# Two-part image kernel on eight cores: centring matrix loaded first, two sequence loads issued later, the key's remainder on GpSimd, the second image's convolution ahead of the second scan tile

## Chip, cores and metric

The kernel runs on one Trainium2 chip, on all 8 cores (two dies of four). The batch has 16 images; each core computes 2 of them, with no traffic between cores, so all cores run the same instructions. The metric is the device time in microseconds of the slowest core. Before the change it is 372.16 us, the median of 3 runs (371.47 to 372.21).

## The reference, cut to what matters

```
x = x + conv_part(group_norm(x))          # "first half"
x = x + attention_part(group_norm(x))     # "second half"

conv_part:   three branches (x, x flipped in width, x flipped in height), each:
   h  = conv3x3(x) + bias                 # 96 -> 32 channels
   xn = layer_norm(h over channels)       # a sequence of 1024 positions
   y  = mamba(xn) + skip * xn             # state-space scan, 64 inner channels x 16 states
 concat -> layer_norm -> 96x96 projection

mamba:  x, z = in_proj(u);  x = silu(causal conv of 4 taps);  dt, B, C = x_proj(x)
        dt = softplus(dt_proj(dt))
        h_t = exp(dt_t * A) * h_(t-1) + dt_t * x_t * B_t ;  y_t = sum_s h_t C_t
        (y + x * D) * silu(z) -> out_proj

attention_part: q, k, v from a 96 x 288 projection; three branches of neighbourhood
   attention (windows 3, 5, 7 with dilations 1, 2, 3, two heads of 16) with relative
   position biases; softmax; times v; 96x96 projection
```

## The kernel before, in words

The kernel is a program written per engine. The function `schedule()` builds one list of work items and copies it to the five engines (`pe` = TensorE, `act` = ScalarE, `dve` = VectorE, `pool` = GpSimd, `sp` = SyncE, which only issues DMAs). Each engine walks its list in order and runs the items that it has code for; semaphores tie the engines together. `put` appends items, `at(slot, ...)` hangs items beside a slot of the scan, one slot later on all engines but TensorE unless `lag=0` is given.

Start: the weights are loaded, the convolution taps are turned (`center_taps`, L944: nine small matmuls that multiply the taps by the 32x32 centring matrix `center`, a block of the tensor `consts`), group statistics of image 0 are taken (`stats`, L1453 and L1456), averaged over groups by a matmul (`gmean`, L970), and the normalized image is written with padding. `warm` items (L951) are matmuls on zeros. All of TensorE's work stands behind one wait for the whole of `consts` (1 DMA, 384 KB, L1229).

Convolution: `("conv", I, h, a, b)` is taps a to b of half h of image I, one tap being 96x512 fp32 (L990). `var` (L1001), `xhat` (L1535) and `flip` turn a convolved half into normalized sequences `xseq`. Image 0 is convolved before the scan starts, image 1 in pieces beside it.

Scan: 2 images x 3 branches give 6 sequences U, each of 8 tiles of 128 rows (8 channels x 16 states) by 1024 positions, 48 tiles T in all. Per tile: `decay` (L929 for the first three tiles, then L1087) spreads dt over the states into PSUM; ScalarE takes the exponential (L1227); `input` (L929, then L1067) spreads dt*x; VectorE multiplies by B (`tile`, L1593) and scans (L1600); GpSimd multiplies by C (L1749); `sum` (L1104) adds over states. For tile T on VectorE the multiplication stands ahead of the scan of tile T-1. dt and dt*x of a sequence are split into bf16 parts, and SyncE moves them into `stack` by 4 DMAs (`("stack", U)`, L889). B and C go through HBM (`bc_store` L893, `bc_load` L901). From the third sequence on, the input projections `in_z`, `in_x` (L1033) read `xn4`, which SyncE fills by one DMA of 512 KB (`("xn4", U)`, L869). SyncE is in order too: an item behind a waiting one waits.

Between the halves: q and k of image 0 (f = 0 is q, f = 1 is k) are split into three bf16 parts: `ahi` on ScalarE, `arest` (L789), `amid` on ScalarE, `alo` (L793). Remainders of k are taken by VectorE into the buffer `sq`, those of q by GpSimd into `rest`. `qk_load` (L915) moves each part to its places, 12 DMAs of 192 KB per image, and the first `score` matmul (L1171) waits for all 12. `sq` is also what `center` on ScalarE writes for image 1, behind a wait for `alo` of k. Then come 50 attention pairs with the rest of image 1's work beside them.

## Time and profile before

The profiled execution took 373.38 us; its slowest core is core 3 with a span of 371.6 us from its first to its last instruction (1.8 us lie around it). The other cores' spans are 366.5 to 370.6 us.

| engine | busy us | share of the span | instructions |
|---|---|---|---|
| PE (TensorE matmul) | 297.5 | 80% | 1507 |
| DVE (VectorE) | 282.7 | 76% | 526 |
| ACT (ScalarE) | 212.3 | 57% | 450 |
| POOL (GpSimd) | 195.4 | 53% | 182 |

How to read it: no engine is busy throughout, because the stages have different limits. The first 59 us are the setup and the convolution of image 0; from 59 to 270 us the 48 tiles are scanned; from 286 us on the attention pairs run.
### The profile page before, as it was taken

How to read it: one execution, taken by the hardware profiler on the slowest of the kernel's cores; microseconds unless marked ns; L12 is line 12 of the kernel's file. 1: busy time of each engine (PE TensorE's matmuls, PEld its weight loads, DVE VectorE, ACT ScalarE, POOL GpSimd, SP SyncE). 2: the span in 40 equal slices, each digit the busy share in tenths (PEclk: the TensorE clock that was granted, in tenths of full speed). 3: DMA queues.
4: the chain of work that ended last, by engine and by line, in shares of the span. 5: the costliest groups of instructions: out<-in, count | busy, mean ns of one | idle time of the engine just before them, and what ended most of it. 6: DMA issues, size and time to landing. Idle time of an engine off the chain costs nothing.

```text
span 371.6 us, 4802 instructions; the slowest of 8 cores (366.5 to 371.6 us)
## 1 busy us (share of the span) xinstructions
PE 297.5 (80%) x1507; PEld 120.3 (32%) x1507; DVE 282.7 (76%) x526; ACT 212.3 (57%) x450; POOL 195.4 (53%) x182
## 2 busy tenths in 40 slices
PE   2999999977676777975768687579887999997884
PEld 2534223312110111111111021112226956975652
DVE  3513257886799959999999999999954567688983
ACT  1111576448676537567277355248443798888881
POOL 1200003563668946885687487579551573754650
PEclk9999999997865856789698898857997589999999
DMA  7877521763032711640250026000487009900101
GB/s 188 167 52 86 99 40 43 162 156 85 0 56 53 163 54 14 136 120 0 63 133 18 2 73 140 0 0 1 64 111 81 0 2 128 130 4 2 44 1 44
DMA packets 16251, 25.22 MB, mean 68 GB/s; under 512 B 3006, under 2 KB 10384, under 8 KB 16226
## 3 DMA queue, kind: packets, MB, share of 16 engines
q1 hardware_dynamic: 16082, 24.52, 35.9%
q10 hardware_dynamic: 144, 0.39, 0.4%
q8 instruction: 12, 0.20, 0.3%
q14 instruction: 13, 0.11, 0.1%
HBM read 11.92 MB, written 3.57 MB: 42 GB/s over the span
## 4 chain that ended last, share of the span: by engine, by line
PE 43%; DVE 24%; issue 16%; ACT 8%; DMA 7%; SPq 0%; ACTq 0%; DVEq 0%; POOL 0%
DVE hs L1600 9%; PE psum L990 9%; DVE hs L1593 5%; PE psum L1191 3%; PE psum L1146 3%; PE psum L1155 3%; PE psum L1214 3%; DMA qk_st<-parts 3%; PE psum L1087 2%; DMA stack<-part 2%; PE psum L1104 2%; PE psum L1013 2%; DVE stack L1644 2%; PE psum L1171 2%; ACT early L1227 2%
## 5 line engine op out<-in xcount | busy, mean ns | idle before, releaser
L1749 POOL TENSOR_TENSOR hs<-hs,arena 128x1024 f32<-128x1024 f32 x47 | 111.3, 2368 | 64.5 <-DVE hs L1600 24.5
L1600 DVE TENSOR_TENSOR_SCAN hs<-psum,hs 128x1024 f32<-128x1024 f32 x48 | 109.3, 2277 | 1.5 <-ACT psum L1227 1.5
L1227 ACT ACTIVATE psum<-psum,a_col 128x1024 f32<-128x1024 f32 x48 | 52.1, 1085 | 71.8 <-PE psum L1087 67.8
L1593 DVE TENSOR_TENSOR hs<-psum,arena 128x1024 f32<-128x1024 f32 x48 | 58.1, 1211 | 17.0 <-PE psum L1067 11.3
L1776 POOL TENSOR_TENSOR stack<-stack,rden 128x384 f32<-128x384 f32 (+4 forms) x50 | 34.8, 698 | 35.7 <-DVE rden L1651 35.5
L1087 PE MATMUL psum<-stack,pick_dt 96*128 96x512 bf16 x90 | 34.9, 478 | 22.2 <-DVE hs L1600 22.2
L1227 ACT ACTIVATE stack<-stack,mx 128x192 f32<-128x192 f32 (+4 forms) x100 | 41.2, 415 | 12.5 <-DVE mx L1644 12.4
L1067 PE MATMUL psum<-stack,pick_dt 96*128 96x512 bf16 x90 | 34.7, 476 | 12.6 <-DVE hs L1593 10.3
L1104 PE MATMUL psum<-hs,consts 128*32 128x512 f32 x192 | 35.2, 819 | 0.2
L990 PE MATMUL psum<-early 96*96 96x512 f32 x72 | 35.0, 626 | 0.0
L1644 DVE CUSTOM_DVE_ANT_0 stack<-psum,bias 128x192 f32<-128x192 f32 (+4 forms) x100 | 27.2, 309 | 8.5 <-PE psum L1171 8.0
L1191 PE MATMUL psum<-consts,stack 128*96 128x128 f32 (+4 forms) x164 | 27.5, 284 | 1.7 <-POOL stack L1776 0.7
L747 DVE COPY xz<-psum 96x512 f32<-96x512 f32 (+1 forms) x32 | 21.7, 678 | 6.1 <-PE psum L1191 6.0
L1087 PEld LDWEIGHTS psum<-stack,pick_dt 96*128 96x128 bf16 x90 | 6.9, 105 | 57.1 <-DVE hs L1600 37.9
L1067 PEld LDWEIGHTS psum<-stack,pick_dt 96*128 96x128 bf16 x90 | 6.7, 106 | 53.4 <-DVE hs L1593 26.6
L802 POOL TENSOR_TENSOR hs<-hs,part 128x512 f32<-128x512 f32 x1 | 1.2, 1156 | 42.6 <-ACT part L1227 42.6
L1191 PEld LDWEIGHTS psum<-consts,stack 128*96 128x96 f32 (+4 forms) x164 | 18.6, 136 | 3.9 <-issue 1.9
L1155 PE MATMUL psum<-wts,early 96*80 96x32 f32 (+4 forms) x164 | 18.7, 271 | 0.8 <-ACT xseq L1227 0.7
L1227 ACT ACTIVATION_READ_ACCUMULATOR stack<-stack,mx 128x1 f32 (+3 forms) x100 | 18.9, 189 | 0.0
L1155 PEld LDWEIGHTS psum<-wts,early 96*80 96x80 f32 (+4 forms) x164 | 18.1, 193 | 2.2 <-issue 0.9
L990 PEld LDWEIGHTS psum<-early 96*96 96x96 f32 x72 | 11.6, 171 | 20.2 <-issue 20.0
L1227 ACT ACTIVATE part<-arena 128x512 bf16<-128x512 f32 x20 | 12.0, 624 | 6.6 <-DVE arena L1571 5.0
(187 smaller groups left out, 487.4 us busy)
## 6 DMA issues: line engine op xcount, KB each, us to landing
arena<-bc_scratch SPq DMA_DIRECT2D x10, 512.0 KB
stack<-part SPq DMA_DIRECT2D x24, 192.0 KB, 3.1
qk_st<-parts SPq DMA_DIRECT2D x12, 192.0 KB, 6.5
hs<-parts SPq DMA_DIRECT2D x12, 192.0 KB, 6.2
xn<-xseq SPq DMA_DIRECT2D x4, 512.0 KB, 6.9
xin<-in_x SPq DMA_DIRECT2D x2, 384.0 KB, 8.8
out<-xin SPq DMA_DIRECT2D x4, 192.0 KB, 2.2
plane_scratch<-plane_scratch SPq DMA_DIRECT2D x2, 332.8 KB
```

The costliest lines, as they stand in the source:

```text
L990: i = nc.tensor.matmul(conv_ps[I][h][0:C, :], conv_w[:, tap, :], xpad[:, I, y0 + h * H // 2:y0 + (h + 1) * H // 2, x0:x0 + W], start=tap = ...
L1067: i = nc.tensor.matmul(dx_ps[:, columns(h)], pick_dt[:, t // 2, :], stack[:, v, 1, 2 * h + t % 2, :], start=True, stop=True)
L1087: i = nc.tensor.matmul(dt_ps[T % 2][:, columns(h)], pick_dt[:, t // 2, :], stack[:, U % 2, 0, 2 * h + t % 2, :], start=True, stop=True)
L1104: i = nc.tensor.matmul(y_ps[o:o + CB, :], sum_states[:, m, :], hs[:, (U * TILES + 2 * m + g) % RING, columns(h)], start=m == 0, stop=m == ...
L1155: m = nc.tensor.matmul(front[0:nk, index * CB:(index + 1) * CB], positions(xg[:, br, :], br, i, c), v_w[:, br, :], start=True, stop=True)
L1191: m = nc.tensor.transpose(pt_ps[0:nk, bank(I, p), o:o + nq], sc[0:nq, ring(I, p), h, at:at + nk], ident[0:nq, 0:nq])
L1227: return nc.scalar.activation(out, in_, func, **k)
L1593: tt(hs[:, T % RING, :], dx_ps, bc[:, v, 0, :], ALU.mult).then_inc(u_done, 1)
L1600: nc.vector.tensor_tensor_scan(state, dt_ps[T % 2], state, 0.0, ALU.mult, ALU.add).then_inc(scan_done, 1)
L1644: nc.vector.tensor_tensor_reduce(sc[0:nq, r, h, 0:nk], s_ps[0:nq, bank(I, p), h * SEG:h * SEG + nk], bias(br, i, h), -1.0, 3e38, ALU.add, ...
L1749: tt(state, state, bc[:, v, 1, :], ALU.mult).then_inc(hc_done, 1)
L1776: tt(e, e, rden[0:nq, r, :].rearrange("p (h o) -> p h o", o=1).to_broadcast([nq, HEADS, nk]), ALU.mult).then_inc(norm_done, 1)
```

## The change

Five edits:

- `consts` is loaded by three DMAs, the 32x32 block `center` first. `center_taps` waits for that block alone; `gmean` and GpSimd's `select` wait for the other two. The first `warm` item has 4 matmuls where it had 6.
- Image 1's convolution: taps 1 to 8 of its first half and the first 4 of its second half stand ahead of the second tile's `input`, the last 5 right behind it. Before, they were spread over the slots up to tile 4. Its `var` and `xhat` items move up with it.
- Image 1's `flip` items are 2 slots up, and the `xn4` load of sequence 3 goes with them (slot 8 to 6).
- The `xn4` loads of sequences 4 and 5 go later: slot 12 to 14 and 18 to 22.
- `arest` and `alo` of k run on GpSimd (buffer `sq` as before), those of q on VectorE. For image 0 the key's `arest` and `amid` stand ahead of the last scan; `alo` of k and the loads follow in a new order.

```
-    put(("center_taps",), ("warm", 6), ("stats", 0), ("gmean", 0), ...
+    put(("center_taps",), ("warm", 4), ("stats", 0), ("gmean", 0), ...
-        ("bc", 0, 1), ("bc", 1), conv(1, 0, 1, 4), ("bc", 0, 2), ("bc", 0, 3), ("decay", 0, 0), ("input", 0, 0), conv(1, 0, 4, 6), on=("pe",))
+        ("bc", 0, 1), ("bc", 1), conv(1, 0, 1, 9), ("bc", 0, 2), ("bc", 0, 3), ("decay", 0, 0), ("input", 0, 0), conv(1, 1, 0, 4), on=("pe",))
-        ("hi", 0, 1), on=("act",))
+        ("hi", 0, 1), conv(1, 0, 1, 9), on=("act",))
-            at((8, 12, 18)[n - 3], ("xn4", n), lag=0)
+            at((6, 14, 22)[n - 3], ("xn4", n), lag=0)
-    at(0, conv(1, 0, 6, 9))
-    at(2, ("var", 1, 0))
-    at(4, ("xhat", 1, 0), lag=0)
-    for n in range(3):
-        at(1 + n, conv(1, 1, 3 * n, 3 * n + 3))
+    at(0, conv(1, 1, 4, 9))
+    at(1, ("var", 1, 0))
+    at(3, ("xhat", 1, 0), lag=0)
-    at(5, ("var", 1, 1))
-    at(7, ("xhat", 1, 1), lag=0)
+    at(2, ("var", 1, 1))
+    at(4, ("xhat", 1, 1), lag=0)
-        at(8 + br, ("flip", 1, br, None), lag=0)
+        at(6 + br, ("flip", 1, br, None), lag=0)
-    at(slot(5, 7), ("qk_load", 0, 1, 0), lag=0)
+    at(slot(5, 7), ("qk_load", 0, 1, 0), ("arest", 0, 1), ("amid", 0, 1), lag=0)
-        ("ahi", 0, 0), ("arest", 0, 1), ("arest", 0, 0), ("amid", 0, 1), ("qk_load", 0, 0, 0), ("amid", 0, 0), ("gate", last),
-        ("out", 1, 0), ("out", 1, 1), ("alo", 0, 1), ("alo", 0, 0), ("zero", 1), *(("qk_load", 0, f, m) for m in (1, 2) for f in (1, 0)))
+        ("ahi", 0, 0), ("alo", 0, 1), ("qk_load", 0, 1, 1), ("qk_load", 0, 0, 0), ("gate", last), ("arest", 0, 0), ("amid", 0, 0),
+        ("out", 1, 0), ("out", 1, 1), ("alo", 0, 0), ("zero", 1), ("qk_load", 0, 1, 2), ("qk_load", 0, 0, 1), ("qk_load", 0, 0, 2))
...
-            pe.wait_ge(consts_loaded, 16)
...
+                    pe.wait_ge(center_loaded, 16)
                     pe.wait_ge(conv_loaded, 16)
...
-            act.dma_start(consts[:, :], io["consts"]).then_inc(consts_loaded, 16)
+            act.dma_start(center, io["consts"][CONST_AT["center"]]).then_inc(center_loaded, 16)
+            at = CONST_AT["center"][1]
+            for cols in (slice(at.stop, CONST_COLS), slice(0, at.start)):
+                act.dma_start(consts[:, cols], io["consts"][:, cols]).then_inc(consts_loaded, 16)
...
-                elif name in ("arest", "alo") and item[2]:        # VectorE
+                elif name in ("arest", "alo") and not item[2]:
-                elif name in ("arest", "alo") and not item[2]:    # GpSimd
+                elif name in ("arest", "alo") and item[2]:
```

TensorE around the first tiles. L990 is the convolution (one row counts taps), L929 the spreading matmuls (four for a decay and an input), L1044 the B and C projections, L1001 `var`; the line numbers of the changed kernel are one lower. Before:

```order
L1048 MATMUL psum<-xz,wts 32x512 x2
L990 MATMUL psum<-early 96x512 x3
L1044 MATMUL psum<-xz,qk_st 128x512 x2
L929 MATMUL psum<-hs,qk_st 128x512 x4
L990 MATMUL psum<-early 96x512 x2
L929 MATMUL psum<-hs,qk_st 128x512 x2
L1044 MATMUL psum<-xz,qk_st 128x512
L990 MATMUL psum<-early 96x512 x3
L929 MATMUL psum<-hs,qk_st 128x512 x4
L990 MATMUL psum<-early 96x512 x3
L929 MATMUL psum<-hs,qk_st 128x512 x2
L1067 MATMUL psum<-stack,pick_dt 128x512 x2
```

And now:

```order
L1047 MATMUL psum<-xz,wts 32x512 x2
L989 MATMUL psum<-early 96x512 x8
L1043 MATMUL psum<-xz,qk_st 128x512 x2
L928 MATMUL psum<-hs,qk_st 128x512 x4
L989 MATMUL psum<-early 96x512 x4
L928 MATMUL psum<-hs,qk_st 128x512 x2
L1043 MATMUL psum<-xz,qk_st 128x512
L989 MATMUL psum<-early 96x512 x5
L928 MATMUL psum<-hs,qk_st 128x512 x4
L1000 MATMUL psum<-sq,consts 96x512
L928 MATMUL psum<-hs,qk_st 128x512 x2
L1066 MATMUL psum<-stack,pick_dt 128x512 x2
```

Ahead of the first group of four L929 there are 5 taps more, and ahead of the second group of four 9 more (17 where there were 8).

SyncE around the third sequence. `xn` is the load of a whole sequence, `stack` the four loads of a sequence's parts, `arena` the broadcast of B and C. Before, from sequence 2's B and C on:

```order
L901 DMA arena<-bc_scratch 128x1x1024 x2
L869 DMA xn<-xseq 128x1x1024
L889 DMA stack<-part 96x2x512 x4
L893 DMA bc_scratch<-bc_raw 2x32x512
L869 DMA xn<-xseq 128x1x1024
L901 DMA arena<-bc_scratch 128x1x1024 x2
L889 DMA stack<-part 96x2x512 x4
```

And now:

```order
L900 DMA arena<-bc_scratch 128x1x1024 x2
L888 DMA stack<-part 96x2x512 x4
L868 DMA xn<-xseq 128x1x1024
L892 DMA bc_scratch<-bc_raw 2x32x512
L900 DMA arena<-bc_scratch 128x1x1024 x2
L888 DMA stack<-part 96x2x512 x4
L868 DMA xn<-xseq 128x1x1024
```

Each sequence load now stands behind the parts' loads of the sequence before.

ScalarE at the end of the scan (`parts<-early` is `ahi`, `parts<-sq` and `parts<-rest` are `amid`, `early<-psum` evacuates q). Before:

```order
L1227 ACTIVATE parts<-early 96x1024
L1227 ACTIVATE psum<-psum,a_col 128x1024
L1227 ACTIVATE early<-psum,q_bias 96x512 x2
L1227 ACTIVATE parts<-early 96x1024
L1227 ACTIVATE parts<-sq 96x1024
L1227 ACTIVATE parts<-rest 96x1024
```

And now:

```order
L1226 ACTIVATE parts<-early 96x1024
L1226 ACTIVATE psum<-psum,a_col 128x1024
L1226 ACTIVATE early<-psum,q_bias 96x512
L1226 ACTIVATE parts<-sq 96x1024
L1226 ACTIVATE early<-psum,q_bias 96x512
L1226 ACTIVATE parts<-early 96x1024
L1226 ACTIVATE parts<-rest 96x1024
```

The middle part of k now stands ahead of the second half of q and of q's high part.

## Rows read from the trace of the kernel before

**Rows 1.** Cores: span and mean granted TensorE clock of each.
```profile
core 3: 371.6 us, clock 0.867
...
core 5: 370.6 us, clock 0.866
```

**Rows 2.** Page, the span in 40 slices: busy tenths of VectorE.
```profile
DVE  3513257886799959999999999999954567688983
```

**Rows 3.** Timeline, core 3, start: start us, us, engine, line, instruction, [idle before <-releaser].
```profile
0.75 0.41 ACTq L1229 DMA_DIRECT2D consts<-in_consts  x1
...
7.27 3.44 PE L944 MATMUL psum<-consts,hs 32*96 32x32 f32 x18 [7.27 <-DMA consts<-in_consts]
...
10.08 0.20 DVE L1456 BATCH_NORM_AGGREGATE small<-bst 96x2 f32<-96x12 f32 x1
...
10.64 2.80 PE L951 MATMUL psum<-ys 96*96 96x512 bf16 x6
...
13.23 0.37 PE L970 MATMUL psum<-small,consts 96*96 96x2 f32 x2
```

**Rows 4.** DMA issues, first 20 us: KB each, us to landing.
```profile
hs<-in_conv_w SPq DMA_DIRECT2D x1, 108.0 KB, 4.1
```

**Rows 5.** Timeline, core 5: the same group mean there.
```profile
11.20 0.37 PE L970 MATMUL psum<-small,consts 96*96 96x2 f32 x2
```

**Rows 6.** Timeline, core 3, TensorE around the first tiles.
```profile
62.67 2.82 PE L990 MATMUL psum<-early 96*96 96x512 f32 x6
...
65.42 1.99 PE L929 MATMUL psum<-hs,qk_st 64*128 64x512 f32 x8
```

**Rows 7.** Timeline, core 3, VectorE: first tile, second scan, two waits.
```profile
59.06 1.22 DVE L1593 TENSOR_TENSOR hs<-psum,arena 128x1024 f32<-128x1024 f32 x1 [2.33 <-PE psum L929]
...
68.60 2.28 DVE L1600 TENSOR_TENSOR_SCAN hs<-psum,hs 128x1024 f32<-128x1024 f32 x1
...
89.15 1.22 DVE L1593 TENSOR_TENSOR hs<-psum,arena 128x1024 f32<-128x1024 f32 x1 [3.03 <-PE psum L1104]
...
95.13 1.22 DVE L1593 TENSOR_TENSOR hs<-psum,arena 128x1024 f32<-128x1024 f32 x1 [2.56 <-PE psum L1067]
```

**Rows 8.** Busy time of VectorE from first tile to ninth scan's end.
```profile
59.06:105.77 46.71, 37.98 (x29) 0.89 0.35 83
```

**Rows 9.** Windows, core 3: PE, PEld, DVE, ACT, POOL busy, clock, DMA share, GB/s.
```profile
86.00:88.00 2.00, 2.00 (x8) 0.45 (x10) 0.12 (x1) 1.37 (x2) 1.74 (x1) 0.50 0.25 57
```

**Rows 10.** Timeline, core 3, the third sequence's first tile (T = 16).
```profile
117.44 0.59 SPq L869 DMA_DIRECT2D xn<-xseq  x1
...
123.69 5.38 SPq L889 DMA_DIRECT2D stack<-part  x4
...
129.79 1.93 PE L1104 MATMUL psum<-hs,consts 128*32 128x512 f32 x8
...
133.83 1.01 PE L1067 MATMUL psum<-stack,pick_dt 96*128 96x512 bf16 x2 [2.12 <-DMA stack<-part]
...
134.94 1.22 DVE L1593 TENSOR_TENSOR hs<-psum,arena 128x1024 f32<-128x1024 f32 x1 [4.63 <-PE psum L1067]
```

**Rows 11.** Timeline, cores 2 and 5: the same tile there.
```profile
131.07 1.23 DVE L1593 TENSOR_TENSOR hs<-psum,arena 128x1024 f32<-128x1024 f32 x1 [1.39 <-PE psum L1067]
...
133.54 1.23 DVE L1593 TENSOR_TENSOR hs<-psum,arena 128x1024 f32<-128x1024 f32 x1 [4.01 <-PE psum L1067]
```

**Rows 12.** Timeline, core 3, from the last scan to the first score.
```profile
267.05 1.23 DVE L1604 TENSOR_TENSOR hs<-hs,arena 128x1024 f32<-128x1024 f32 x1
...
270.04 2.13 POOL L789 TENSOR_TENSOR rest<-early,parts 96x1024 f32<-96x1024 f32 x1 [3.52 <-ACT parts L1227]
...
273.54 3.00 DVE L793 TENSOR_TENSOR parts<-sq,parts 96x1024 bf16<-96x1024 f32 x1
...
286.60 0.77 PE L1171 MATMUL psum<-qk_st 96*128 96x192 bf16 x4 [1.96 <-DMA qk_st<-parts]
```

**Rows 13.** Window, core 3, while the parts of q and k are loaded.
```profile
274.00:277.00 3.00, 2.56 (x6) 0.65 (x4) 2.54 (x1) 0.34 (x1) 2.67 (x4) 1.00 1.08 124
```

More of the change, by code:

```diff
@@ L184, in values @@
         return [[x for step in g for x in (step, ("value", *step[1:3]))[:1 + (step[3] == 7 + (step[2] == 2))]] for g in groups]
-    put(("center_taps",), ("warm", 6), ("stats", 0), ("gmean", 0), ("warm", 2), ("turn_taps",), ("gvar", 0), ("warm", 5), ("gscale", 0), ("apply", 0), ("a_col",), ("stats", 1))
+    put(("center_taps",), ("warm", 4), ("stats", 0), ("gmean", 0), ("warm", 2), ("turn_taps",), ("gvar", 0), ("warm", 5), ("gscale", 0), ("apply", 0), ("a_col",), ("stats", 1))
     put(conv(0, 0, 0, 4), ("conv_bias",), ("gmean", 1), conv(0, 0, 4, 6), ("gvar", 1), ("gscale", 1), ("apply", 1), conv(0, 0, 6, 9))
@@ L546, in program @@
         consts_loaded = sem("consts_loaded")
+        center_loaded = sem("center_loaded")
         w_loaded = sem("w_loaded")
@@ L946, in _ @@
                 elif name == "warm":
-                    if item[1] == 6:
+                    if item[1] == 4:
                         pe.wait_ge(warm_zeroed, 1)
@@ L968, in _ @@
                     I = item[1]
+                    pe.wait_ge(consts_loaded, 16 * 2)
                     pe.wait_ge(mv_done, I + 1)
@@ L1679, in _ @@
                 if name == "select":
-                    pool.wait_ge(consts_loaded, 16)
+                    pool.wait_ge(consts_loaded, 16 * 2)
                     pool.wait_ge(w_loaded, 16)
```

## The prediction

> **What bounds the kernel now.** I read the cores first: the profiled execution took 373.38 us, and its slowest core, core 3, has a span of 371.6, core 5 one of 370.6 [rows 1]. All run the same instructions, so where one is late against another a stall is to be looked for that only some have. Then the page's slices: VectorE is full from about 102 us to the end of the scan and has gaps at 60 to 102 us [rows 2]. From tile 8 on, whatever delays VectorE delays the end one for one; before that a delay can be taken up by its gaps. Ahead of the first tile TensorE is the path, and between scan and attention it is a row of DMAs. So the change has four places on the path, which I take in order of time, in the clock of the old trace.
>
> **Start.** TensorE begins at 7.27, when `consts` has landed (issued 0.75), takes 3.44 for the taps and 2.80 for six warm matmuls, and so reaches the group mean at 13.23, though VectorE had the statistics at 10.08 + 0.20 = 10.28 [rows 3]. The conv weights landed 4.1 after their issue at 0.75, at 4.9 [rows 4]. The 4 KB of `center` are small beside these 108 KB and issued at the same moment; I take them as there by then. Between 0 and the 6.5 us that all of `consts` took, the row of 4.1 is the nearest, as the same kind of load. Then taps from 4.9 to 8.3, four warm matmuls of 0.43 (2.80 over six, less the pipeline's tail) to 10.1, and the group mean at 10.35: 2.9 earlier. The rest of `consts` is issued some 0.9 later behind `center` and is needed at 10.35; landed at 7.27 + 0.9 = 8.2 it is covered by the warm matmuls. On core 5 the group mean is at 11.20 [rows 5], so it gains only 11.20 - 10.0 = 1.2. Bounds for core 3: 0.9 (consts or the image lands 2 us later than here) to 2.9. Whether TensorE's upper clock comes earlier by the same time is open: with it staying at 1.2 GHz up to the old moment, half of the gain would go. Value: **-2.9**.
>
> **First tiles.** One tap costs 2.82/3, some 0.86 from start to start [rows 6]. Ahead of the first decay stand 5 more, so the first multiplication goes from 59.06 to 63.4; ahead of the third tile's input (the pair of L929 at 65.42) stand 9 more: 9 x 0.86 = 7.7, so the second scan goes from 68.60 to 76.3 [rows 6, 7]. Is that made up? VectorE is busy 37.98 of the 46.71 us from the first tile to the end of the ninth scan, idle 8.7 [rows 8]. Now it idles 4.3 ahead of the first tile, and has two multiplications, one remainder, one scan and three softplus steps (1.14 + 0.68 + 2.2 + 1.15 + 2.1 = 7.3) for the 11.7 us up to 75.1: 4.4 idle. That is 8.7 again. From 75.1 on nothing of the convolution stands between tiles, and the waits of 3.03 at 89.15 and 2.56 at 95.13 [rows 7], where TensorE was behind convolution, `var` and `in_x`, go. What is late next is ScalarE: `in_x` with its two table loads and the exponential of tile 6 still lie on one row, and TensorE's `var` of the second half waits for ScalarE to have read that of the first, some 4 us with a decay behind it. I count 0.7 for that, which takes away the 0.7 by which VectorE alone would come out ahead (75.1 + 29.9 of work left = 105.0 against 105.77). Removing convolution also leaves TensorE sparse earlier: its granted clock was 0.50, the 1.2 GHz level, at 86 to 88 us already [rows 9]. At 1.2 GHz `var`, `in_z`, `in_x` on that row cost 0.86 more each, at most 1.5 of it on the path: I add 0.5. Value **+0.5**; bounds -1.0 (neither wait) and +7.7 (nothing made up).
>
> The Trainium skill (TensorE: Matmul & The Clock Gate, Why this matters for your kernels) says to leave no long gap between bursts of matmuls since the clock falls back to half; by that rule the sparser stretch is cold throughout, +1.5 here, and this is part of the slower rival below. The trace agrees in kind, with 0.50 at 86 us.
>
> **Third sequence.** SyncE issued a 512 KB sequence load at 117.44, ahead of the four part loads at 123.69, whose issue took 5.38. Tile 16's input stood ready behind the sum (129.79 + 1.93 = 131.7) and waited 2.12 for the DMA, up to 133.83; VectorE stood 4.63 idle [rows 10]. Now the sequence load goes behind the parts. Input at 131.7, VectorE at 132.8 for 134.94: 2.1 earlier, and no part of that can be taken up later, as VectorE is full. On core 2 the same wait is 1.39 and on core 5 4.01 [rows 11], so the bounds are 0 (the B and C broadcast, 1 MB, is what delays) and 4.63 - 1.39 = 3.2. Its follower is TensorE's sum itself. Value **-2.1**. The moved load has its first reader 5 slots later; at some 3.4 us a slot that covers the 9 us that the slowest load here took. The load of sequence 5 and the flips two slots up sit under the full VectorE: 0 each; if a flip held up an exponential it would cost its own 1.2.
>
> **Scan to attention.** The first score waits for all 12 loads, last one landed at about 286.4 [rows 12]. Nine of them follow one another from about 270, with the DMA engines' share at 1.08 [rows 13]: that row of DMAs is the bound, not the splitting. It starts when the first part is ready: before, q's high part, which GpSimd awaited up to 270.04. Now the key's remainder: GpSimd was idle 3.52 ahead of that, so it is free at 266.5, takes 2.13 [rows 12], and ScalarE takes about half of that for the middle part, so 269.8. Gain 0.2. Beside it, GpSimd's remainder starts ahead of VectorE's last product (267.05, two SBUF operands). The nearest row is the pair where VectorE's L793 took 3.00 beside GpSimd's, and ran about 1.1 of it after GpSimd ended [rows 12]; so the last product ends 1.6 later, at 269.9. Behind it stand sum, gate and `out`. That row had been held by `sq` until 276.54 and is now free of it; it still comes out 1.1 earlier, and TensorE waits for DMAs anyway. Value **-0.2**, bounds +1.6 (the stall comes through) and -2.0 (TensorE's whole wait of 1.96 ahead of the score goes).
>
> The Trainium skill (SBUF — State Buffer, Who interferes with whom) states that a VectorE operation with two SBUF inputs blocks for the whole of a GpSimd operation that reads SBUF and began first; this speaks against the move and would give the same 1.6 of stall. No row here has L1604 beside GpSimd.
>
> **Sum** on core 3: -2.9 + 0.5 - 2.1 - 0.2 = -4.7, span 366.9. Core 5: 370.6 - 1.2 + 0.5 - (4.01 - 1.39) - 0.2 = 367.1, now the slowest. With the 1.8 around the span 368.9, that is 4.5 under the profiled 373.38. That execution lies 1.2 above the median of 372.16, which by the same difference gives 367.7; since part of that 1.2 may be core 3's stall, which is counted already, I take the middle: **368.2 us**.
>
> **Rivals.**
> - *Half a gain.* The stall at tile 16 comes from the broadcast, or the start's gain is lost to the slow clock or to the image landing late. For: the other cores have both smaller already, and only the slowest core counts. Against: the 512 KB are the only load that the fourth sequence's parts do not have in front. 368.2 + 2.1 = 370.3.
> - *More than this.* The gaps of VectorE go wholly and the attention starts 2 us earlier: 368.2 - 1.0 - 1.8 = 365.4. Against it: DMA share 1.08 while the parts load.
> - *Slower: the convolution in front is not made up.* Place: tiles 1 to 7. The second scan starts 7.7 late; the price decides by how much of it the later waits give back. At all of it, 0; at the 3.03 + 2.56 of the two waits alone, 2.1 remain, and with a cold TensorE and a stall or two on ScalarE's row 4.8 or more would make it slower than before: 368.2 + 5.3 = 373.5. For it: the clock at 86 us; against it: ScalarE and TensorE have under 80% to do there.
>
> **How the numbers follow.** My forecast 0.55, half a gain 0.2, more 0.12, slower 0.13. Within 0.2% of 372.16 (371.4 to 372.9, what a measurement of this kernel can't tell from no change) falls a tail of the second and a third of the last. Faster 0.82, same 0.08, slower 0.10. The range holds 366.0 from the side of the gains and reaches to 371.9 into the half gain and the edge of the slower one.
>
> **What would show it.** After the change: L944 starts near 5 and L970 near 10.3; the first multiplication falls later against L970 by 4.3, the second scan by 7.7, the ninth by under 1.5; no wait over 1.5 ahead of L1593 between tiles 3 and 8; the wait on `stack` at tile 16 is gone and VectorE's idle time there is 1.3 to 2.6; the loads of parts start 0.2 earlier against the last scan and the score starts with them. It would be wrong if VectorE still waits over 2 us for TensorE or ScalarE after the third tile, if `consts` becomes what L970 waits for, or if the part loads of the third sequence still take over 6 us.

## The result and the profile after

The changed kernel is slower: 374.58 us (median of 11 runs, 372.31 to 377.8) against 372.16 us (median of 11 runs of the kernel before, 370.26 to 374.99). Ratio 1.0061, 95% interval 1.0033 to 1.0088. The prediction said 368.2 us, 366.0 to 371.9: wrong in size and in sign. (The ratios here and below leave out executions in which one die ran disturbed, while the medians of the experiments count them.)

Line numbers of the changed kernel: scan L1603, multiplication ahead of it L1596, group mean L969, convolution L989, variance L1000, part loads L888. The page after, with the answer to [rows 2] in it (`PEclk` is the granted clock of TensorE by slice, in tenths):

```profile
span 372.6 us, 4801 instructions; the slowest of 8 cores (369.1 to 372.6 us)
...
DVE  4424155595999979999999999999744465886883
...
PEclk9999999965965886996685969757995599996999
```

The clock line of the page before:

```profile
PEclk9999999997865856789698898857997589999999
```

Both are of the slowest core of their execution. In the ninth and tenth slices, 75 to 93 us, the clock reads 6 and 5 where it read 9 and 7. These are the tiles from which the convolution was moved away.

To see where the time went I laid the eight cores of both profiles beside each other, by the start of an instruction that both have (means over the cores, us):

| stretch | before | after | difference |
|---|---|---|---|
| start to the group mean | 11.98 | 10.25 | -1.73 |
| to the first scan | 48.27 | 52.34 | +4.07 |
| first to ninth scan | 42.20 | 41.34 | -0.86 |
| ninth to 17th scan (third sequence begins) | 34.05 | 33.15 | -0.90 |
| 17th to last scan | 124.52 | 124.70 | +0.18 |
| last scan to the first score | 21.84 | 21.35 | -0.49 |
| 50 score matmuls of image 0, to the first of image 1 | 42.74 | 43.53 | +0.79 |
| from there to the end | 40.34 | 41.41 | +1.07 |
| sum | 365.94 | 368.07 | +2.13 |

The sum is that of the single profiled executions and agrees with the 2.4 us between the medians. Two places hold most of the miss: the convolution in front, which gives back 0.86 of its 4.07, and the attention (the last two rows), which the prediction had left alone.

**Start.** Timeline of core 3, after, the answer to [rows 3], and behind it the three loads of the constants from the table of DMA issues (KB, us to landing):

```profile
0.74 0.43 ACTq L1229 DMA_DIRECT2D consts<-in_consts  x1
1.21 0.92 ACTq L1232 DMA_DIRECT2D consts<-in_consts  x2
...
3.48 3.44 PE L942 MATMUL psum<-consts,hs 32*96 32x32 f32 x18 [3.48 <-DMA consts<-in_consts]
...
8.60 0.20 DVE L1459 BATCH_NORM_AGGREGATE small<-bst 96x2 f32<-96x12 f32 x1
...
11.47 0.48 PE L969 MATMUL psum<-small,consts 96*96 96x2 f32 x2 [2.68 <-DMA consts<-in_consts]
```

```profile
consts<-in_consts ACTq DMA_DIRECT2D x1, 304.0 KB, 6.2
...
consts<-in_consts ACTq DMA_DIRECT2D x1, 64.0 KB, 9.7
...
consts<-in_consts ACTq DMA_DIRECT2D x1, 4.0 KB, 2.7
```

The taps start at 3.48 for 7.27, and the statistics are there at 8.8, but the group mean waits 2.68 us for the last load, 64 KB issued last and landed after 9.7 us. Seven of eight cores wait so, 0.44 to 3.00 us; core 5 has its group mean at 11.58 for 11.20 [rows 5].

**First tiles.** VectorE on core 3 after (timeline), the answer to [rows 7]:

```profile
62.06 1.22 DVE L1596 TENSOR_TENSOR hs<-psum,arena 128x1024 f32<-128x1024 f32 x1 [6.62 <-PE psum L928]
63.21 0.68 DVE L801 TENSOR_TENSOR hs<-hs,part 128x512 f32<-128x512 f32 x1
...
75.04 2.28 DVE L1603 TENSOR_TENSOR_SCAN hs<-psum,hs 128x1024 f32<-128x1024 f32 x1
...
93.97 1.22 DVE L1596 TENSOR_TENSOR hs<-psum,arena 128x1024 f32<-128x1024 f32 x1 [3.61 <-PE psum L1103]
```

From 73.90 to 90.3 VectorE is full, as predicted, and then it waits 3.61 us for TensorE. TensorE of the same core, by timeline and then by windows (columns: length, busy time of PE, PEld, DVE, ACT, POOL, granted clock, DMA share, GB/s), the answer to [rows 9]:

```profile
79.19 1.10 PE L1000 MATMUL psum<-sq,consts 96*96 96x512 f32 x2 [2.71 <-ACT sq L1226]
...
82.50 1.98 PE L1032 MATMUL psum<-xn,wts 128*64 128x512 f32 x4 [0.19 <-ACT sq L1226]
...
88.17 1.98 PE L1032 MATMUL psum<-xn,in_xw 128*64 128x512 f32 x4 [1.88 <-ACT xz L1226]
...
91.89 1.94 PE L1103 MATMUL psum<-hs,consts 128*32 128x512 f32 x8
```

```profile
76.00:80.00 4.00, 1.29 (x4) 0.34 (x3) 4.00 (x3) 3.45 (x5) 1.96 (x1) 1.00 0.76 156
80.00:92.00 12.00, 9.38 (x25) 1.79 (x27) 10.33 (x10) 5.81 (x8) 9.49 (x6) 0.53 0.30 83
```

With the convolution gone from between the tiles TensorE does 1.29 us of work in 76 to 80 us, and from 80 to 92 us its granted clock is 0.53, in effect the 1.2 GHz level. The two inputs of the third sequence take 1.98 us each and the sum 1.94; at 2.4 GHz they take 1.08 and 1.06 (`f2_hot` below). Before the clock fell, TensorE of this core had stood idle for 2.71 us, waiting for ScalarE ahead of the variance at 79.19. On the mean of the cores the clock of 80 to 90 us fell from 0.80 to 0.52.

**Tile 16.** Timeline of core 3 after, the answer to [rows 10]:

```profile
125.25 2.65 SPq L888 DMA_DIRECT2D stack<-part  x4
128.00 0.59 SPq L868 DMA_DIRECT2D xn<-xseq  x1
...
133.27 1.23 DVE L1596 TENSOR_TENSOR hs<-psum,arena 128x1024 f32<-128x1024 f32 x1 [1.41 <-PE psum L1066]
```

The issue of the part loads takes 2.65 for 5.38, the wait for `stack` is gone, and VectorE waits 1.41 for 4.63.

**Scan to attention and image 0's pairs.** Timeline of core 3 after, the answer to [rows 12]; the last two rows stand among image 0's scores:

```profile
263.45 2.12 POOL L788 TENSOR_TENSOR sq<-early,parts 96x1024 f32<-96x1024 f32 x1
...
264.37 2.29 DVE L1607 TENSOR_TENSOR hs<-hs,arena 128x1024 f32<-128x1024 f32 x1
...
283.39 0.77 PE L1170 MATMUL psum<-qk_st 96*128 96x192 bf16 x4 [1.55 <-DMA qk_st<-parts]
...
311.67 1.21 DVE L788 TENSOR_TENSOR rest<-early,parts 96x1024 f32<-96x1024 f32 x1
...
320.51 0.34 PE L1170 MATMUL psum<-qk_st 96*128 96x192 bf16 x2 [0.22 <-DVE mx L1647]
```

VectorE's last product takes 2.29 us for 1.23: it ends 1.09 us after GpSimd's remainder (265.57). The Trainium skill (SBUF — State Buffer, Who interferes with whom) says that such an operation is blocked while GpSimd holds the shared port; by that rule it gets going only at 265.57. The trace agrees: from there to its end are 1.09 us, and alone it takes 1.23. As predicted this costs the end nothing. What was not predicted is the row at 311.67. The choice of engine is one line for both images, so in the middle of image 0's pairs VectorE now subtracts for q of image 1 (311.67 and 316.01, 1.21 us each), between masks that TensorE and ScalarE wait for.

### The profile page after: what moved, and what is told of

Its sections match the earlier page's. It is cut to its first block, busy times and chain, and to the rows that moved or that the text cites. A ratio compares the mean times of both kernels' runs of the same rounds, so it can differ in the third digit from the quotient of the medians.

```text
span 372.6 us, 4801 instructions; the slowest of 8 cores (369.1 to 372.6 us)
## 1 busy us (share of the span) xinstructions
PE 301.9 (81%) x1505; PEld 121.6 (33%) x1505; DVE 281.5 (76%) x526; ACT 212.5 (57%) x450; POOL 196.8 (53%) x182
## 3 DMA queue, kind: packets, MB, share of 16 engines
q1 hardware_dynamic: 16082, 24.52, 34.5%
## 4 chain that ended last, share of the span: by engine, by line
PE 39%; DVE 25%; issue 17%; ACT 8%; DMA 8%; ACTq 0%; DVEq 0%; SPq 0%; POOL 0%
DVE hs L1603 10%; PE psum L989 9%; DVE hs L1596 5%; DMA qk_st<-parts 3%; PE psum L1103 3%; PE psum L1086 3%; PE psum L1190 3%; PE psum L1145 2%; DMA consts<-in_consts 2%; PE psum L1213 2%; PE psum L1012 2%; DVE stack L1647 2%; PE psum L1066 2%; ACT stack L1226 2%; DMA stack<-part 2%
## 5 line engine op out<-in xcount | busy, mean ns | idle before, releaser
L1603 DVE TENSOR_TENSOR_SCAN hs<-psum,hs 128x1024 f32<-128x1024 f32 x48 | 109.4, 2279 | 1.0 <-ACT psum L1226 1.0
L1596 DVE TENSOR_TENSOR hs<-psum,arena 128x1024 f32<-128x1024 f32 x48 | 58.2, 1213 | 19.0 <-PE psum L928 10.2
L1779 POOL TENSOR_TENSOR stack<-stack,rden 128x384 f32<-128x384 f32 (+4 forms) x50 | 36.4, 728 | 37.0 <-DVE rden L1654 36.7
L1086 PE MATMUL psum<-stack,pick_dt 96*128 96x512 bf16 x90 | 35.4, 484 | 24.5 <-DVE hs L1603 24.5
L1226 ACT ACTIVATE stack<-stack,mx 128x192 f32<-128x192 f32 (+4 forms) x100 | 41.2, 415 | 13.4 <-DVE mx L1647 13.4
L1066 PE MATMUL psum<-stack,pick_dt 96*128 96x512 bf16 x90 | 35.3, 483 | 10.8 <-DVE hs L1596 8.6
L1103 PE MATMUL psum<-hs,consts 128*32 128x512 f32 x192 | 34.4, 797 | 0.4 <-DVE hs L1607 0.3
L989 PE MATMUL psum<-early 96*96 96x512 f32 x72 | 34.0, 620 | 0.0
L989 PEld LDWEIGHTS psum<-early 96*96 96x96 f32 x72 | 11.8, 171 | 19.4 <-issue 19.3
```

Of the source, the lines that this page charges most:

```text
L989: i = nc.tensor.matmul(conv_ps[I][h][0:C, :], conv_w[:, tap, :], xpad[:, I, y0 + h * H // 2:y0 + (h + 1) * H // 2, x0:x0 + W], start=tap = ...
L1066: i = nc.tensor.matmul(dx_ps[:, columns(h)], pick_dt[:, t // 2, :], stack[:, v, 1, 2 * h + t % 2, :], start=True, stop=True)
L1086: i = nc.tensor.matmul(dt_ps[T % 2][:, columns(h)], pick_dt[:, t // 2, :], stack[:, U % 2, 0, 2 * h + t % 2, :], start=True, stop=True)
L1103: i = nc.tensor.matmul(y_ps[o:o + CB, :], sum_states[:, m, :], hs[:, (U * TILES + 2 * m + g) % RING, columns(h)], start=m == 0, stop=m == ...
L1226: return nc.scalar.activation(out, in_, func, **k)
L1596: tt(hs[:, T % RING, :], dx_ps, bc[:, v, 0, :], ALU.mult).then_inc(u_done, 1)
```

## Experiments

"Before" is always the kernel before, timed beside it on the same chip. Theory A through the first four: each part of the change has its own effect, and the sum is what was measured.

### One part at a time

`e1_start` has the start only, `e2_conv` the convolution only, `e3_load` the places of the sequence loads only (that of sequence 3 goes from slot 8 to 6 here too), `e4_key` the key's remainder only; each diff is its share of the diff above. The lines that name them:

```
e1  ("warm", 6) -> ("warm", 4);  act.dma_start(center, ...); two more loads of consts
e2  conv(1, 0, 1, 4) -> conv(1, 0, 1, 9);  conv(1, 0, 4, 6) -> conv(1, 1, 0, 4);  var, xhat, flips up
e3  (8, 12, 18)[n - 3] -> (6, 14, 22)[n - 3]
e4  ("arest", 0, 1), ("amid", 0, 1) behind the first qk_load;  item[2] <-> not item[2]
```

> The kernel before with only the start changed: the centring matrix loaded ahead of the other constants, which follow in two loads, and four warm matmuls for six. Theory A (each part has its own effect, as the two traces read): the group mean waits for the later loads of the constants on most cores, as in the changed kernel (mean over cores 10.25 us against 11.98, but core 5 at 11.58 against 11.20), and the tiles follow it: time lower by 0.5 to 1.7 us, about -1.0. Rival B (the start decides nothing, since TensorE's clock or the image's load sets the first tile): first scan at the same moment as before, mean over cores 60.2 +- 0.3, and no change of the time (within 0.5 us). Rival C: the slowest core is one that loses by the split loads: +0.4.

> The kernel before with only image 1's convolution ahead of the second tile, its variances two or three slots up and its flips up to two slots up. Theory A (the convolution in front is made up only in part, since TensorE falls to its lower clock behind it): against the group mean the first scan comes 4.0 later (48.3 to 52.3), first to ninth scan takes 41.3 for 42.2, the granted clock from 80 to 90 us is 0.50 to 0.56 on all cores, and the time goes up by 2.5 to 3.2 us. Rival B (the gaps of VectorE take it up, as was predicted, and the changed kernel lost its time in the attention): under +1.0.

> The kernel before with only the two sequence loads moved (from slots 8, 12, 18 to 6, 14, 22). Theory A (the load ahead of the third sequence's part loads is what tile 16 waits for): ninth to seventeenth scan takes 33.15 for 34.05 on the mean of the cores, and on core 3 some 3 less; the slowest core gains 1 to 2: -0.9 to -2.0 us. Rival B (core 3's wait was a matter of one execution, and the slowest core of another execution has it not): -0.9 or less.

> The kernel before with only the key's remainders on GpSimd, the query's on VectorE, and the new order of the parts and their loads ahead of the first image's attention. Theory A (both images swap engines, and for the second image VectorE's two subtractions of the query now lie between masks that TensorE waits for): first score 0.5 earlier against the last scan, the first image's 50 pairs take 43.5 for 42.7, and the second image's 0 to 3 more by how often TensorE falls to its lower clock there: +0.3 to +2.0 us. Rival B (the longer attention in the changed kernel came from the times at which its earlier parts ended, not from the swap): -0.2 to -0.5, with 42.7 for the first image.

| run | median us (before 373.98) | ratio, 95% interval | what moved, mean over cores |
|---|---|---|---|
| start | 371.68 | 0.9961 (0.9916 to 1.0005) | group mean 10.21, first scan 58.67 |
| convolution | 375.09 | 1.0063 (1.0019 to 1.0108) | group mean to first scan 51.67, first to ninth scan 41.07, granted clock of 80 to 90 us 0.50 to 0.67 |
| sequence loads | 372.80 | 0.9987 (0.9949 to 1.0024) | ninth to 17th scan 33.21 |
| key's remainder | 374.46 | 1.0022 (0.9976 to 1.0067) | last scan to score 21.68, image 0's pairs 43.64 |

In the three runs without the new start the group mean stood at 11.25, 11.29 and 11.70, so 11.4 is a better measure of before than the 11.98 of one execution; the start gains 1.2. The convolution costs as much as the whole change does, though its first scan came 3.4 us later and not 4.0, and its clock fell to 0.50 to 0.56 on two cores and not on all. The four ratios multiplied give 1.0033, which their intervals don't tell from the 1.0061 of the whole change. The start, the loads and the key's remainder can't be told from nothing by their times alone: the rivals that expected no change are inside the intervals. Only the traces speak against them, with the first scan at 58.67, with 33.21 where theory A gave 33.15, and with 43.64 where it gave 43.5. Of the 0.5 us that the first score was to come earlier, the key's part shows 0.16.

### Is it TensorE's clock behind the convolution?

`f1_hot` and `f2_hot` are the convolution's part plus matmuls on zeros in TensorE's idle time, 7 and 29 of them; nobody reads the result. `f3_var` puts the variances, their use and the flips back.

```
+                elif name == "hot":
+                    pe.wait_ge(conv_copied, 2)
+                    for n in range(item[1]):
+                        nc.tensor.matmul(y_ps[0:C, :], warm[0:C, 0:C], warm[0:C, :], start=True, stop=True)
f1: ("hot", 4) ahead of ("var", 1, 1), ("hot", 3) ahead of ("in_x", 2)
f2: 12 and 12, and ("hot", 5) ahead of ("in_z", 2)
f3: conv as in e2; at(2, var 1 0), at(4, xhat 1 0), at(5, var 1 1), at(7, xhat 1 1), flips at 8 + br
```

> The kernel before with image 1's convolution ahead of the second tile (as in the run of that part alone) and, beside it, seven matmuls on zeros whose result nobody reads: four ahead of the second variance of image 1 and three ahead of the third sequence's input for x, both in stretches where TensorE had nothing to do. Theory A (the convolution in front is not made up because TensorE then runs at 1.2 GHz from 80 to 92 us, and the matmuls and hand-overs between it and ScalarE grow by some 3 us ahead of the seventh tile): the granted clock from 80 to 90 rises above 0.8, VectorE's wait of 3.61 us ahead of that tile falls under 1.2, first to ninth scan takes 38.5 to 39.5 for 41.07, and the time is within 0.6 us of the kernel before. Rival B (the hand-overs of the front banks cost it, whatever the clock): the clock rises, but the wait stays over 2.5 and the time 2.0 to 2.8 above. Rival C (seven matmuls don't hold the clock): clock 0.5 to 0.65, nothing else changes, or the time is up by another 0.5.

> Image 1's convolution ahead of the second tile, but its two variances, their use and the flips in the slots of the kernel before. Rival B (the second variance stands in front of two decays and of the third sequence's input for z, and waits 2.71 us for ScalarE): without it there the input for z starts at 78 to 80 for 82.5, that for x some 3 sooner, the wait ahead of the seventh tile is under 1.5, first to ninth scan 39 to 40: +0.3 to +1.2 us against before. Theory A (the clock): it falls as well, the two inputs take 1.98 each, and since the variances come later between decays the waits are the same in sum: 40.5 to 42, +2.0 to +3.0 us.

> Image 1's convolution ahead of the second tile, as in the run of that part alone, and beside it 29 matmuls on zeros whose result nobody reads (some 0.22 us each): 12 ahead of the second variance, 5 ahead of the third sequence's input for z, 12 ahead of that for x. They fill the idle time of TensorE in 75 to 88 us, which seven of them did not. Theory A (it is TensorE at 1.2 GHz that stretches the chain ahead of the seventh tile): the granted clock stays at 1.00 up to 92 us, the wait of 3.6 us goes under 1.0, first to ninth scan takes 38 to 39.3 for 41.07, and the time is within 0.6 us of the kernel before. Rival B (the hand-overs between TensorE and ScalarE): the clock stays up but the wait is over 2.5, and the time stays 2.0 to 2.8 above.

Seven did nothing to the time: 376.09 us for 372.71 of before, ratio 1.0065 (1.0026 to 1.0104), which is rival C. But its eight cores differ. Five have a clock of 0.50 to 0.54 from 80 to 92 us, and take 41.2 to 41.6 us from first to ninth scan; three (cores 0, 5 and 7) have 0.72 to 0.81, and take 39.2 to 40.0. The program is the same on all, so this already speaks for the clock. Twenty-nine gave 374.1 for 373.73, ratio 1.0009 (0.9977 to 1.0042). Core 3 of that run: the same window, and from the timeline TensorE's two inputs and VectorE's multiplication of the seventh tile:

```profile
80.00:92.00 12.00, 11.21 (x49) 3.96 (x49) 11.60 (x10) 8.56 (x13) 9.99 (x5) 1.00 0.25 69
```

```profile
81.59 1.08 PE L1038 MATMUL psum<-xn,wts 128*64 128x512 f32 x4
...
86.16 1.08 PE L1038 MATMUL psum<-xn,in_xw 128*64 128x512 f32 x4
...
89.34 1.23 DVE L1598 TENSOR_TENSOR hs<-psum,arena 128x1024 f32<-128x1024 f32 x1 [0.40 <-PE psum L1109]
```

Clock 1.00, inputs 1.08 us, the wait 0.40 for 3.61, and first to ninth scan 38.50 us on every core (41.07 without). So the same order of instructions costs 2.6 us less there when useless work keeps TensorE at 2.4 GHz: theory A. It is this stretch that shows it; of the times alone the intervals, 1.0009 (0.9977 to 1.0042) and 1.0063 (1.0019 to 1.0108), still overlap.

`f3_var` is no clean test of the hand-overs. It was slower still, 378.12 us, ratio 1.0100 (1.0036 to 1.0164, three executions), with 43.59 from first to ninth scan, more than either theory gave. The input for z came not at 78 to 80 us but at 81.77 on core 3, 0.7 earlier than in the changed kernel, since TensorE waited 3.29 us for VectorE ahead of it and not for ScalarE; the late variance then stood in the way at 94.59 at the lower clock (2.02 us for 1.10).

The Trainium skill (TensorE: Matmul & The Clock Gate, Why this matters for your kernels) says to leave no long gap between bursts of matmuls, as the clock falls back. By that rule the convolution between the tiles did a second job. `f2_hot` agrees in kind: with the idle time filled the clock was 1.00 where it had been 0.50 to 0.67.

### The start, mended

`g1_start2` loads the matrix of the group mean by itself too, and the rest in one load that nothing of the statistics waits for.

```
-CONSTS = [("ident", ...), ("center", CB, CB), ("rep_center", ...), ("mean_dir", ...), ("mean_grp", C, C), ...
+CONSTS = [("center", CB, CB), ("mean_grp", C, C), ("ident", ...), ("rep_center", ...), ("mean_dir", ...), ...
+            act.dma_start(center, ...).then_inc(center_loaded, 16)
+            act.dma_start(mean_grp, ...).then_inc(grp_loaded, 16)       # gmean waits for this one
+            act.dma_start(consts[:, cols], ...).then_inc(consts_loaded, 16)   # conv_bias and select wait
```

> The kernel before with the start changed in another way: the centring matrix and the matrix of the group mean stand first among the constants and are loaded by themselves, the rest in one load that only the convolution's bias and later users wait for; four warm matmuls for six. Theory A (in the version with the constants in two later loads it was these that the group mean waited for, and behind them stands only the image): the group mean comes with the image's statistics, mean over cores 8.8 to 9.8 us for 10.2, and the tiles follow: -1.8 to -2.6 us against the kernel before. Rival B (the small loads land no sooner beside the big ones): -1.0 to -1.4, as with the two loads. Rival C (TensorE runs at its lower clock further into the convolution, for it has had less to do before): the group mean early, but the first scan gains under 0.5 more.

370.56 us for 372.71, ratio 0.9932 (0.9902 to 0.9962). The group mean is at 8.35 to 8.58 on all eight cores, the first scan at 56.68 on their mean. Timeline of core 3, and the load of the group mean's matrix from the DMA issues:

```profile
3.26 3.44 PE L945 MATMUL psum<-consts,hs 32*96 32x32 f32 x18 [3.26 <-DMA consts<-in_consts]
6.63 1.94 PE L952 MATMUL psum<-ys 96*96 96x512 bf16 x4
...
7.34 0.20 DVE L1462 BATCH_NORM_AGGREGATE small<-bst 96x2 f32<-96x12 f32 x1
...
8.37 0.37 PE L973 MATMUL psum<-small,consts 96*96 96x2 f32 x2
```

```profile
consts<-in_consts ACTq DMA_DIRECT2D x1, 36.0 KB, 4.9
```

The taps still wait for a load, up to 3.26, but the group mean no longer does; the warm matmuls are now what stands ahead of it. With 3.0 us ahead of the old group mean this is what the prediction had counted on, and the tiles keep it: the stretch to the first scan is 48.23 us for 48.27.

### The tile-16 wait, and the engines image by image

`v1_three` is start, loads and key's remainder, but with the engines swapped for image 0 alone:

```
-                elif name in ("arest", "alo") and item[2]:
+                elif name in ("arest", "alo") and item[1] == item[2]:      # VectorE; GpSimd the others
```

> The changed kernel without the convolution's part, and with the engine swap for the first image alone (GpSimd the key's remainders of image 0, VectorE those of image 1, as before the change). Theory A (the parts add up; the second image's two subtractions on VectorE cost the 0.9 in the first image's attention): the first image's 50 pairs back at 42.75 us for 43.6, first score 0.15 to 0.5 earlier against the last scan, sum -1.2 - 0.55 - 0.15 = -1.9 us. Rival B (the pairs got longer by something else in the new order of the parts): 43.5 stays, -1.0.

Image 0's pairs are back at 42.75 us, so the 0.8 to 0.9 was the swap for image 1, and the first score stands 21.57 behind the last scan for 21.84. But the time, 372.82 for 372.71, ratio 0.9989 (0.9963 to 1.0015), shows less than the sum of -1.9. One thing that can take the rest is seen at tile 16 on its two slowest cores, 4 and 7. VectorE of core 4, and of core 3, which has it not:

```profile
132.99 1.22 DVE L1597 TENSOR_TENSOR hs<-psum,arena 128x1024 f32<-128x1024 f32 x1 [4.81 <-PE psum L1068]
...
131.11 1.23 DVE L1597 TENSOR_TENSOR hs<-psum,arena 128x1024 f32<-128x1024 f32 x1 [1.50 <-PE psum L1068]
```

No DMA is waited for on either. I read the same wait, the granted clock of the 6 us ahead of it and a wait for `stack`, on the eight cores of the profiles of before, after and the twelve runs up to `v3_three` below (wait of VectorE in us, cores in brackets):

| clock ahead | loads in front, waits for `stack` | loads in front, no such wait | loads moved |
|---|---|---|---|
| 1.00 | 1.78 to 3.90, mean 2.84 (25) | 1.30 to 2.36, mean 1.72 (26) | 1.33 to 2.19, mean 1.82 (21) |
| 0.60 to 0.80 | 2.69 to 4.01, mean 3.32 (5) | 2.44 to 2.50 (13) | 2.44 to 2.48 (8) |
| 0.50 to 0.56 | 4.49 to 5.04, mean 4.78 (6) | 4.81 to 4.93 (5) | 4.81 to 4.82 (3) |

Moving the loads takes the wait for `stack` away: it stands on 36 of 80 cores with the loads in front, on none of 32 with them moved. It is worth about 1 us on cores at 2.4 GHz. The waits of 4.8 go with the clock of 0.50 to 0.56, with the load or without. From ninth to 17th scan, the mean of the same profiles is 34.01 us with the loads in front and 33.55 with them moved.

Core 3 of the profile before, at 4.63 us and 0.55, was at the lower clock too. Whether such cores also explain the times of all twelve executions of `v1_three` isn't shown.

### A better place for the taps, and the best versions

In the kernel before, three taps (78.40 to 81.05 on core 3) stand ahead of tile 4's decay while TensorE idles 2.30 us behind tile 5's input. `c1_taps` moves them into that gap; `v2_two` has that and the mended start; `v3_three` the moved sequence loads as well.

```
-    for n in range(3):
+    for n in range(2):
         at(1 + n, conv(1, 1, 3 * n, 3 * n + 3))
+    beside.setdefault(("pe", 4), []).insert(0, conv(1, 1, 6, 9))     # other engines as before
```

> The kernel before with the last three taps of image 1's convolution one slot later on TensorE alone, behind tile 4's decay and tile 5's input and ahead of the third sequence's input for x. Theory A (those taps, 2.7 us, stood in front of a decay and an input for which ScalarE and VectorE waited 3.68 and 1.53 us, while TensorE idled 2.30 right after): both waits go, later ones of 3.03 and 2.56 give back some of it, first to ninth scan 40.0 to 41.2 for 42.1: -0.9 to -2.0 us. Rival B (VectorE's later waits grow by what this one loses, since their chain goes over the third sequence's x): within 0.4 us.

> The kernel before with two changes: the start with the centring matrix and the matrix of the group mean loaded by themselves, and the last three taps of image 1's convolution one slot later. If the parts add up: -0.68 and -0.53%, so -4.5 us (ratio 0.988). If the second is worth less with the first (TensorE's clock falls at another moment then): -2.5 to -3.5.

> The same with the changed kernel's places of the two sequence loads (slots 6, 14, 22) in addition. Theory A (the load ahead of the third sequence's part loads costs the cores that it meets 2 us): another -0.5 to -1.5 us. Rival B (the wait at tile 16 follows TensorE's clock at 126 to 134 us, as on the two cores where it was 4.8 us without that load): within 0.4 us of the version without it, and the wait there 1.4 to 1.6 us where the clock is 1.00 and over 2 where it is not.

`c1_taps`: 371.65 for 372.71, ratio 0.9947 (0.9915 to 0.9979), first to ninth scan 39.07, a larger gain than expected (40.0 to 41.2); the granted clock of 80 to 90 us is 0.86 for 0.80, so what is order and what is clock isn't told apart. `v2_two`: 365.98 for 373.73, ratio 0.9803 (0.9759 to 0.9847), more than the -1.2% of the sum, though its trace has both parts as they were alone (group mean at 8.49, first to ninth scan 39.32); why the time gains more wasn't tried. `v3_three`: 367.1, ratio 0.9822 (0.9772 to 0.9871). The last two overlap: the loads' place shows no gain in the time, which is rival B, and its wait of 4.81 us on one core at clock 0.50 too.

`v2_two` still had VectorE waiting 3.6 to 4.7 us at some 87 us. `v4_skip` takes two instructions that wait for ScalarE out of the way of a decay and an input:

```
-    at(5, ("var", 1, 1));  at(7, ("xhat", 1, 1), lag=0)
+    at(6, ("var", 1, 1));  at(8, ("xhat", 1, 1), lag=0)
+        if T == 6:  put(("skip_x", 0))       # behind the input of tile 7, not ahead
```

> The version with the two small loads first and the last three taps a slot later, and in addition two waits of TensorE for ScalarE's x of the third sequence taken from in front of tile work: the second variance of image 1 one slot later (its use too), and the skip matmuls of the first sequence behind the input of tile 7 instead of ahead of it. Theory A (they stand in front of a decay and an input: TensorE waited 2.79 us at 83.2, and VectorE 3.6 to 4.7 at 87.6): the wait falls under 2.0, first to ninth scan 38.0 to 38.6 for 39.3, and -0.6 to -1.3 us against that version, so -1.9 to -2.4 us more than 361.. in span is not expected. Rival B (the wait comes from the lower clock in 84 to 88 us, 0.57): the wait moves to the next tile and the time stays within 0.4 us of that version.

364.15 for 373.07, ratio 0.9764 (0.9706 to 0.9822), the fastest measured, though its interval overlaps that of `v2_two`. First to ninth scan takes 35.80 us for 39.32, a larger gain than theory A gave (38.0 to 38.6). VectorE does the same 25 instructions there in both, 34.5 us on core 3; its idle time between them fell from 5.85 to 2.74, and the wait of 3.61 at 87.6 us is gone. Window of core 3:

```profile
84.00:88.00 4.00, 2.98 (x14) 0.60 (x6) 3.50 (x3) 2.98 (x5) 3.01 (x3) 1.00 0.00 0
```

Order and clock can't be told apart here, since the clock of 80 to 90 us is 1.00 on all cores (0.79 on the mean in `v2_two`), with no useless matmul.

### Do the causes make up the whole?

`w1_mended` is the changed kernel with the start of `g1_start2`, the 29 matmuls of `f2_hot`, and the engines as in `v1_three`.

> The changed kernel with three things mended: at the start the matrix of the group mean is loaded by itself behind the centring matrix and the rest of the constants in one load; behind the convolution 29 matmuls on zeros, whose result nobody reads, in TensorE's idle time of 75 to 88 us; and the engines of the remainders are swapped for the first image alone. Theory A (the causes found make up the whole miss): the parts' own results add up, -2.5 for the start, +0.1 to +0.4 for the convolution, -0.5 for the sequence loads, -0.2 for the key's remainder: -2.6 to -3.2 us against the kernel before, ratio about 0.992. Group mean at 8.5, first scan 52 after it, first to ninth scan 38.5, 42.75 for the first image's pairs. Rival B (something else in the sum of the parts costs time, such as another fall of the clock later on): -1.5 or less gained, with 38.5 and 42.75 in their places.

370.28 for 373.07, ratio 0.9930 (0.9900 to 0.9961), at the lower end of what theory A gave: group mean at 8.36, first scan 51.5 behind it, first to ninth scan 38.50, last scan to score 21.50. Image 0's pairs take some 42.75 us on seven cores and 44.3 on one, a mean of 42.94. Rival B, under 1.5 us gained, is just inside the interval's end of 1.5. So the change, with its defects mended, is about 2.6 us faster than before, and by the two ratios 1.3% slower than `v2_two`, which leaves convolution between the tiles.

## Why the prediction was wrong, step by step

On the mean of the cores the first tiles missed by 2.7 us, the third sequence by 1.2 or more, the start by 1.7 on core 3's forecast, and image 0's pairs, at nothing in the sum, by 0.8.

- *Start, -2.9 on core 3, -1.2 on core 5*: measured -1.76 and +0.38, on the mean of the cores -1.2 (11.4 to 10.2). The step that failed is "the rest of `consts` ... landed at 7.27 + 0.9 = 8.2 it is covered by the warm matmuls". It took the landing of one load and added the delay of its issue; split in two, the second landed at 11.4, and the taps, which started at 3.48 and not at 4.9, could not help. "`consts` becomes what L970 waits for" stood among the signs of error, and came. Its mechanism is sound where the load is arranged for it (`g1_start2`, -2.5 us).
- *First tiles, the delay*: first multiplication +4.3 against the group mean, measured +4.76 on core 3 and +4.87 on the mean; second scan +7.7, measured 63.57 - 55.37 = +8.2. Near.
- *First tiles, made up, +0.5 in all*: measured +3.2 from group mean to ninth scan. The step that failed is the price of the clock: "at 1.2 GHz ... cost 0.86 more each, at most 1.5 of it on the path: I add 0.5". With the clock held the stretch is 38.50, without 41.07, so the term was 2.6, five times what I took. Held, the way from group mean to ninth scan is 51.94 + 38.50 = 90.4, as before the change (90.5): but for the clock nothing would have been lost. I had priced `var`, `in_z` and `in_x` and let other work hide most of that; the decays, inputs and the sum of the same chain take nearly twice as long as well. And I took the wait of 3.03 as gone, where it came back as 3.61: a wait of over 2 us after the third tile was the first of the signs of error. The balance of VectorE's work was right in its result and wrong in a term: 37.98 less 7.3 leaves 30.7 us of work, not 29.9, so VectorE alone comes out even and not 0.7 ahead. The 29.9 fits only if the remainder at the first tile takes 0.68 us and not its old 1.48; it did, but the prediction gives no reason for it.
- The slower rival named this mechanism and this place, at 0.13. Its 373.5 us is near the measured 374.58, but by luck: its price for this stretch, +5.8 with the forecast's own +0.5, was nearly twice the measured +3.2, and the gains that it kept elsewhere didn't come. The 0.50 at 86 us [rows 9] was evidence for it already, and the change took more work out of that stretch.
- *Third sequence, -2.1*: the wait for `stack` went on every core. But it was worth 0.9 on the mean of one profile, 0.5 over all of them, and nothing that the times show. The step failed in adding core 3's 2.12 to the slowest core's time: core 3 was at the lower clock (0.55 in 6 us), where the wait is 4.8 without any load.
- *Scan to attention, -0.2*: measured -0.49 to the first score, and -0.16 with that part alone; the lock cost the last product 1.06 us (1.6 predicted) and the end nothing, as said. The step that failed is not in the sum: the swap of engines acts on both images, and the second image's cost +0.8 to +0.9 in image 0's pairs (43.53 and 43.64 against 42.75).
- *The end*: from image 1's first to its last score a core takes 28.0, 29.5 or 31.0 us in nearly every profile, the longer ones with a stretch at 1.2 GHz. Core 1 of the changed kernel has 30.8 and the row below, before 28.0 and a clock of 1.00. The mean went from 28.94 to 30.01. Over the other runs it lies between 28.35 and 29.90. The four highest means, 29.85 to 30.01, are those of the four kernels with both a new start and the moved loads, but no run tests why, and each is one execution; whether the change drew this or chance did, stays open.

Window of core 1, after:

```profile
336.00:346.00 10.00, 9.05 (x58) 5.73 (x59) 6.61 (x35) 6.52 (x28) 3.79 (x6) 0.66 0.07 20
```

- *The last step of the sum*: the middle of 368.9 and 367.7 is 368.3, not 368.2, which changes nothing.

## What to carry to other kernels

Filler work of TensorE between dependent steps may be what keeps its clock up: before moving it away, list the matmuls of the chain that follows and price all of them at 1.2 GHz. Split a load so that what is waited for first is small and first, and let each reader wait for its own piece; here 64 KB issued last landed last. A line that chooses an engine by one index acts wherever that line runs: look for its other uses before pricing it at one. And a long wait of the slowest core in one profile is to be compared with its clock before it is put down to what released it.

## What the runs showed of the hardware

- 29 matmuls on zeros, 0.22 us each, took 2.6 us off the stretch behind them (38.50 for 41.07), where they kept the clock at 1.00; the ratios of the times are 1.0009 and 1.0063. Seven left the time as it was (1.0065).
- A VectorE subtraction got faster because a GpSimd operation moved away. At the first tile VectorE's remainder fell from 1.48 to 0.68 us, because GpSimd's next remainder (59.97 to 61.13 before) now came after it (64.12); this gave 0.80 us at the first scan, 1.74 for 2.54 from multiplication to scan on all cores, which the change had not aimed at.
- On core 3 a load of 64 KB, issued by ScalarE behind one of 304 KB, took 9.7 us to land, and one of 36 KB ahead of 320 KB took 4.9.
